# A new order of the work at the joints of layer 2's first turns, paired maxima in turn 3, and a later finish in the last turn

### What is the reference?

```python
# layer 0: group norm + SiLU, one head of 128, residual
out = silu(group_norm(x)); q, k, v = conv1x1(out) x3
x = x + conv1x1(softmax(q.T @ k * 128**-0.5) @ v)
# layer 1: channel gain from a pooled MLP, 4 heads of 32, softmax over keys m, values mixed over queries n
x = x * sigmoid(fc2(relu(fc1(mean(x))))) + x
att = softmax(einsum('bhnd,bhdm->bhnm', q, k) / sqrt(32))
o = einsum('bhdn,bhnm->bhdm', v, att)
x = o * sigmoid(conv1x1(o, gate_w)) + o
# layer 2: 8 heads of 16, residual
x = x + (softmax(Q @ K.T / 4) @ V) @ Wo + bo
# layer 3: group norm, 8 heads of 16, residual
x = x + w_proj @ (softmax(q.T @ k / 4) @ v) + b_proj
```

### What does the change do?

At the end of a turn of layer 1, TensorE now computes the next turn's second score tile (`second`) ahead of the last two mixes; ScalarE copies those mixes in the next turn, after its first exponential (turn 3) or its second (turn 4); the two gate products come three and four steps into the entry of turn 4, and one and three steps into that of turn 5; VectorE inverts turn 3's last row sums ahead of the last entry steps. Turn 3's maxima are made in pairs of banks (1, 2) and (3, 4), and one VectorE instruction reduces both banks to two columns. In the last turn the products of `spread_unit` and `out_half` are made in four strips of 32 rows, like the rest of that turn's, and the finish of image 0 starts 8 steps later and ends 12 points later. The ring slots of layers 2 and 3 are shifted by 4, so that the early exponentials find free ones.

```diff
--- before.py
+++ after.py
@@ -143,6 +143,9 @@
 
 FC1_AT, RELU_AT, FC2_AT, TANH_AT, GAIN_AT, SCALE_AT, EXCITE_STEPS = 1, 2, 4, 4, 5, 6, 9
 GATE_STEPS = 6
+
+LEFT_COPY = {2 * SLOTS - 1: 0, 2 * SLOTS: 1}
+GATE_AT = {2 * SLOTS: (3, 4), 2 * SLOTS + 1: (1, 3)}
 QK_STEPS = 2 * 4
 V_STEPS = 2 * 2
 WIDE_STEPS = 10
@@ -184,7 +187,7 @@
 
 LONE_FROM = (2 * STEPS[1] - LATE_POINTS[1]) // 2 + 2
 SPARE_POINTS = [8, 4, 8, 8]
-LAST_SPARE = 40
+LAST_SPARE, LAST_WAIT = 28, 8
 
 
 
@@ -216,7 +219,7 @@
 def ring_slot(n):
 
     first, end = SLOTS * STEPS[0], SLOTS * (STEPS[0] + STEPS[1])
-    return (n - first) % WIDE_RING if first <= n < end else n % RING
+    return (n - first) % WIDE_RING if first <= n < end else (n + (4 if n >= end else 0)) % RING
 
 
 def ring_users():
@@ -406,7 +409,7 @@
             for turn in range(TURNS):
                 layer, points = slot_layer(turn + 1)[1], POINTS[slot_layer(turn)[1]]
                 if turn == TURNS - 1:
-                    along = Alongside(finish(0), FINISH_STEPS, points - LAST_SPARE)
+                    along = Alongside(finish(0), LAST_WAIT + FINISH_STEPS, points - LAST_SPARE)
                 elif layer >= 2:
                     along = Alongside(enter(turn + 1), ENTER_STEPS[layer], points, AHEAD, LATE_POINTS[slot_layer(turn)[1]])
                 else:
@@ -550,6 +553,22 @@
                     ins.then_inc(S["beside_full"], 1)
                     yield from idle(2)
 
+            def use_max_pair():
+
+                t["max_tile"].next()
+                pairs = [pair for pair in ((1, 2), (3, 4)) if not reserved & set(pair)]
+                pair = min(pairs, key=lambda pair: max(free_at[i] for i in pair))
+                for i in pair:
+                    if last_reader[i]:
+                        name, n = last_reader[i]
+                        pe.wait_ge(S[name], t[name].value(n))
+                clock[0] += 1
+                for i in pair:
+                    last_reader[i], free_at[i] = ("max_taken", t["max_taken"].n + 1), clock[0] + MAX_HOLD
+                t["max_taken"].next()
+                max_at.append(side_ps[:, HALF:3 * HALF] if pair == (1, 2) else score_ps[1][:, :])
+                return [side[i] for i in pair]
+
             def use_max_bank(reader):
 
                 t["max_tile"].next()
@@ -586,12 +605,25 @@
                     max_tile(s, layer, tile)
                     yield
 
+            def max_pairs(s, layer):
+
+                for tile in range(0, AHEAD, 2):
+                    if shift_at(tile) is not None:
+                        turn_maxima(s, layer)
+                    u, i = divmod(tile, ROW_TILES[layer])
+                    h, c = 4 * (u // 2) + i // 8, 4 * (u % 2) + i // 2 % 4
+                    for bank_of, keys in zip(use_max_pair(), HALVES):
+                        ins = strips(bank_of, q_rows[s][0:SPLIT, h, chunk(c)], k_rows[s][0:SPLIT, h, keys])
+                    ins.then_inc(S["max_tile"], 1)
+                    yield from idle(2)
+
             def finish_mix(key, s, layer):
                 yield from idle(1 + DENOM_STEPS)
                 yield from spread_inverse(key, pick_b[:, :], 4)
                 yield from out_project(key, s, [w_out[layer][:, g, :] for g in range(QUADS)], 4)
 
             def finish(s):
+                yield from idle(LAST_WAIT)
                 yield from finish_mix(f"finish{s}", s, 3)
 
             mixes, bank_mixes = [0], [0]
@@ -618,13 +650,15 @@
                     t["rows_landed"].n += 2 * len(WIDE_TERMS)
                     yield from idle(WIDE_STEPS - V_STEPS + LAND_STEPS[1])
                 if layer == 2:
-
+                    at = GATE_AT[turn]
+                    yield from idle(at[0])
                     pe.wait_ge(S["mix_out"], t["mix_out"].value(mixes[0]))
                     for i, half in enumerate(HALVES):
                         beside = use_beside(turn, f"gate{i}")
                         tiling(turn)(beside, w["gate"], y[s][:, half]).then_inc(S["beside_full"], 1)
-                        yield from idle(2)
-                    yield from idle(GATE_STEPS - 4)
+                        if i == 0:
+                            yield from idle(at[1] - at[0])
+                    yield from idle(GATE_STEPS - at[1])
                     yield from project(turn, 2, xs[s])
                     t["rows_landed"].n += 2 * len(TERMS) + 1
                     yield from idle(SPLIT_STEPS - V_STEPS + LAND_STEPS[2])
@@ -637,7 +671,7 @@
                 if layer >= 2:
 
                     pe.wait_ge(S["rows_landed"], t["rows_landed"].so_far())
-                    yield from max_of_first_unit(s, layer)
+                    yield from (max_pairs if turn == CROWDED + 1 else max_of_first_unit)(s, layer)
 
 
             tile_0, row_tiles_done = [0], [0]
@@ -751,7 +785,7 @@
                 bank_free(c)
                 for h in range(4):
                     ins = pe.matmul(mix_ps[32 * h:32 * h + 32, :], v_pad[s][:, c, 4 * (u // 2) + h, :],
-                                    probs[:, (n - 1 + h // 2) % RING, HALVES[h % 2]], start=c == 0, stop=c == CH - 1,
+                                    ring(n - 1 + h // 2)[:, HALVES[h % 2]], start=c == 0, stop=c == CH - 1,
                                     tile_position=(0, 32 * h))
                 ins.then_inc(S["probs_used"], 2)
                 if c == CH - 1:
@@ -762,7 +796,7 @@
 
                 pe.wait_ge(S["mix_out"], t["mix_out"].value(MIXES - UNITS[3] + u + 1))
                 spread_at.append(take_side("spread_taken", u + 1, BESIDE_HOLD))
-                pe.matmul(spread_at[u], w["sums"], y[1][:, bank(u)], start=True, stop=True).then_inc(S["spread_full"], 1)
+                strips(spread_at[u], w["sums"], y[1][:, bank(u)]).then_inc(S["spread_full"], 1)
 
             def turn_denominators(u):
 
@@ -789,7 +823,7 @@
 
                 pe.wait_ge(S["unit_scaled"], t["unit_scaled"].value(2 * g + i + 1))
                 beside = use_beside("finish1", f"out{i}") if g == 0 else beside_at["finish1", f"out{i}"]
-                ins = pe.matmul(beside[:, :], w_out[3][:, g, :], y[1][:, bank(2 * g + i)], start=g == 0, stop=g == QUADS - 1)
+                ins = strips(beside, w_out[3][:, g, :], y[1][:, bank(2 * g + i)], g == 0, g == QUADS - 1)
                 if g == QUADS - 1:
                     ins.then_inc(S["beside_full"], 1)
 
@@ -801,6 +835,13 @@
                 if layer == 1:
                     pe.wait_ge(S["rows_landed"], t["rows_landed"].so_far())
                 scores(s, layer, 0, slot_layer(turn - 1)[1], first=first, alone=turn == CROWDED + 1)
+
+            def second(turn):
+
+                s, layer = slot_layer(turn + 1)
+                if turn == CROWDED:
+                    call_in_tile()
+                scores(s, layer, 1, 1, first=tile_0[0] + STEPS[1])
 
             def attention(turn, entry):
                 s, layer = slot_layer(turn)
@@ -823,11 +864,10 @@
                             lend_tile()
                         entry.turn()
                     alone = lone(turn, i + 1)
-                    if j < 2 and not last and not (late and j != alone):
-                        if turn == CROWDED + 1 and i == 0 and j == 0:
-                            call_in_tile()
+                    made = i == 0 and turn in LEFT_COPY
+                    if j < 2 and not last and not made and not (late and j != alone):
                         scores(s, layer, i + 1, slot_layer(turn - 1)[1], (0, 1) if late else [j], alone=alone)
-                    elif turn < TURNS - 1 and last and j == (L0_START[turn] if layer == 0 else int(alone)):
+                    elif turn < TURNS - 1 and last and not made and j == (L0_START[turn] if layer == 0 else int(alone)):
                         start(turn + 1, tile_0[0] + STEPS[layer])
                     if layer == 0:
                         if i and not last and j in (3, 5):
@@ -859,6 +899,7 @@
                 if layer == 0 and turn < SLOTS - 1:
                     mix0(s, 1, range(CH))
                 if layer == 1:
+                    second(turn)
                     for j in range(2):
                         mix1(CH - 1, j)
                     mixes[0] += 1
@@ -1292,6 +1336,10 @@
                     yield from split(turn, s, 3)
                     yield from idle(LAND_STEPS[3] + AHEAD)
 
+            def copy_left(turn):
+
+                copy_mix(slot_layer(turn - 1)[0], 1, UNITS[1] - 1, tile_0[0])
+
             def copy_mix(s, layer, u, tiles_done):
 
                 act.wait_ge(S["probs_used"], t["probs_used"].value(tiles_done))
@@ -1317,7 +1365,7 @@
                 for i in range(STEPS[layer]):
                     n = tile_0[0] + i
                     points = POINTS[layer] // STEPS[layer]
-                    if layer == 1:
+                    if layer == 1 and not (turn == CROWDED and i == 0):
                         for _ in range(points):
                             entry.turn()
                     if layer <= 1:
@@ -1329,10 +1377,14 @@
 
```

(30 more changed lines are left out.)

### What does the profiler show before the change?

How to read it: one execution, slowest core, us unless ns; L and a number is a source line. 1 busy time by engine, 2 the same in 40 slices (tenths; PEclk the granted TensorE clock), 3 DMA queues, 4 the chain that set the end, 5 groups by cost and what they waited for, 6 DMA issues and landing times.

```text
span 650.8 us, 15230 instructions; the slowest of 8 cores (646.2 to 650.8 us)
## 1 busy us (share of the span) xinstructions
PE 591.2 (91%) x6529; PEld 247.9 (38%) x6529; DVE 500.3 (77%) x915; ACT 424.9 (65%) x546; POOL 75.9 (12%) x82
## 2 busy tenths in 40 slices
PE   5889899988878788999999999999999999999896
PEld 4445455332422222534443334343334343334222
DVE  3553456776687996899999778999788999998551
ACT  3464456786793335787777678776668676677671
POOL 3000030030060000050000205000304100012000
PEclk9999999998996779999999999999999999999996
DMA  5000042034080000061000006200003400000000
GB/s 163 0 2 1 1 161 97 1 125 134 2 195 2 2 2 1 3 157 44 3 3 6 3 3 148 52 2 6 3 3 91 108 3 5 5 3 3 34 2 32
DMA packets 12551, 26.08 MB, mean 40 GB/s; under 512 B 2980, under 2 KB 3236, under 8 KB 12356
## 3 DMA queue, kind: packets, MB, share of 16 engines
q1 hardware_dynamic: 12196, 25.04, 13.9%
q10 hardware_dynamic: 288, 0.08, 0.1%
HBM read 2.65 MB, written 1.05 MB: 6 GB/s over the span
## 4 chain that ended last, share of the span: by engine, by line
PE 66%; DVE 16%; issue 7%; ACT 5%; POOL 3%; DMA 2%; ACTq 0%; DVEq 0%; POOLq 0%
PE side_ps L471 20%; PE mix_ps L753 14%; PE score_ps L471 14%; DVE row_max L1508 8%; PE side_ps L476 3%; PE mix_ps L721 3%; PE score_ps L682 3%; PE score_ps L678 2%; DVE probs L1643 2%; PE mix_ps L742 2%; ACT probs L1332 2%; ACT probs L1326 1%; PE side_ps L721 1%; PE side_ps L707 1%; DMA k_wide<-k_low 1%
## 5 line engine op out<-in xcount | busy, mean ns | idle before, releaser
L1508 DVE TENSOR_REDUCE row_max<-side_ps 128x1 f32<-128x512 f32 x489 | 306.7, 680 | 37.3 <-PE side_ps L471 33.8
L1332 ACT ACTIVATE probs<-score_ps 128x1024 f32<-128x1024 f32 x256 | 249.7, 1022 | 88.2 <-PE score_ps L471 88.0
L471 PE MATMUL side_ps<-k_wide,q_wide 96*32 96x512 bf16 x1956 | 195.7, 386 | 11.3 <-DVE row_max L1508 5.7
L471 PE MATMUL score_ps<-q_wide,k_wide 98*32 98x512 bf16 x2048 | 179.4, 380 | 3.1 <-ACT probs L1332 2.8
L753 PE MATMUL mix_ps<-probs,v_pad 128*32 128x512 f32 x1024 | 132.7, 592 | 0.8 <-ACT probs L1332 0.8
L1326 ACT ACTIVATE probs<-probs,row_shift 128x1024 f32<-128x1024 f32 x68 | 77.9, 1146 | 56.9 <-DVE probs L1643 56.5
L1643 DVE TENSOR_SCALAR_CACHE_REDUCE probs<-score_ps 128x1024 f32<-128x1024 f32 x68 | 82.4, 1217 | 25.1 <-PE score_ps L682 14.2
L471 PEld LDWEIGHTS side_ps<-k_wide,q_wide 96*32 96x32 bf16 x1956 | 54.2, 95 | 114.3 <-DVE row_max L1508 49.7
L471 PEld LDWEIGHTS score_ps<-q_wide,k_wide 98*32 98x32 bf16 x2048 | 57.5, 97 | 80.5 <-issue 33.8
L682 PE MATMUL score_ps<-k_wide,q_wide 128*128 128x512 f32 x128 | 56.5, 524 | 13.0 <-DVE probs L1643 10.4
L682 PEld LDWEIGHTS score_ps<-k_wide,q_wide 128*128 128x128 f32 x128 | 23.0, 210 | 49.2 <-DVE probs L1643 25.5
(11 more groups left out here) (172 smaller groups left out, 507.5 us busy)
## 6 DMA issues: line engine op xcount, KB each, us to landing
q_wide<-q_high SPq DMA_DIRECT2D x20, 256.0 KB
k_wide<-k_high SPq DMA_DIRECT2D x20, 256.0 KB
q_wide<-q_high SPq DMA_DIRECT2D x4, 512.0 KB
k_wide<-k_high SPq DMA_DIRECT2D x4, 512.0 KB
q_wide<-q SPq DMA_DIRECT2D x4, 512.0 KB
k_wide<-k SPq DMA_DIRECT2D x4, 512.0 KB
weights_sb<-weights SPq DMA_DIRECT2D x1, 1168.0 KB, 10.3
x_in<-x SPq DMA_DIRECT2D x2, 512.0 KB, 5.2
```

The source lines that it names most:

```text
L471: ins = pe.matmul(tile[rows, :], left[:, rows], right, start=start, stop=stop, tile_position=(0, 32 * strip))
L1332: act.activation(probs[:, n % RING, :], score_ps[n % 2][:, :], ACT.Exp, scale=SCALE[layer]).then_inc(S["probs_ready"], 1)
L1508: vec.tensor_reduce(row_max[s][:, i:i + 1], tile[:, :], AX.X, ALU.max).then_inc(S["max_taken"], 1)
```

### How fast was the old version?

| | |
|---|---|
| time, 3 runs | 652.83, 689.78, 708.96 us (median 689.78) |
| profiled execution | 652.59 us, span 650.8 us on the slowest core, clock 0.965 to 0.976 on all cores |
| busy over the span | PE 91%, DVE 77%, ACT 65%, POOL 12% |
| turn 3, about 163 to 246 us | late part with the maxima from 196 us |
| 208 to 216 us: busy of 8 us | PE 5.87, DVE 8.00, ACT 3.72, granted clock 0.83 |
| 200 to 208 us: busy of 8 us | PE 7.17, DVE 7.33, ACT 2.48, granted clock 0.60 |
| 232 to 240 us: busy of 8 us | PE 5.73, DVE 8.00, ACT 2.58, granted clock 0.82 |
| 248 to 256 us: busy of 8 us | PE 6.78, DVE 3.87, ACT 6.12, granted clock 1.00 |
| 264 to 272 us: busy of 8 us | PE 8.00, DVE 6.98, ACT 5.76, granted clock 1.00 |
| 600 to 610 us: busy of 10 us | PE 8.76, DVE 5.60, ACT 4.50, granted clock 1.00 |

### What did the forecast say?

The prediction took VectorE to bind in turn 3's second half, short waits at the two joints, TensorE from turn 4 in most stretches. Its terms, 1 + 2.2 + 1.3 + 0.7, about 5 us off 652.8, gave 647.8 us, range 642 to 654.

### Did it help?

Change in run time: -0.44%.

| | before | after |
|---|---|---|
| undisturbed runs, lowest to highest | 652.2 to 654.9 us | 649.1 to 653.3 us |
| their mean | 653.6 us | 650.8 us |
| ratio, with its 95% interval | | 0.9956 (0.9940 to 0.9971) |
| profiled execution | 652.59 us | 651.16 us |
| span of the slowest core | 650.8 us (core 5) | 649.4 us (core 1) |

The change made the kernel 2.9 us faster (1.9 to 3.9 us by the interval). Both kernels have runs of about 690 us and more, which are disturbed and left out of the ratio; that is why the 689.78 us given for before is no time to compare with.

What follows compares the result with a forecast made beforehand.

Steps and rivals of the forecast that it cites:

- Joint of turns 2 and 3: Between turns 2 and 3: only ScalarE gets shorter, by one exponential of about 1.1 us moved into idle time; counted 1 us.
- Joint of turns 3 and 4: Between turns 3 and 4: TensorE loses its copied-mix wait and about 1 us before the mixes; 2 to 2.5 us, summed as 2.2.
- Pairs of maxima: Late turn 3, bound by VectorE: 24 pairs replace 48 single maxima; 1.6 us saved in all, entered in the sum as 1.3.
- The wide instruction: Late turn 3: one VectorE instruction over 1024 elements saves about 0.07 us per pair where VectorE is full, 1.6 us in all.
- The coarser hand-over of banks: Late turn 3: handing over banks in pairs may eat part of the 1.6 us that the pairs save.
- What was feared, 0.4 us for each pair: Late turn 3: two pairs leave VectorE waiting for TensorE, 0.4 us more for each of 24 pairs; kernel ends at 657 us.
- Last turn: Last turn: finish moves from where TensorE is full to where ScalarE paces, residual wait goes, strips save tenths; counted 0.7 us.
- tenths: Last turn: the products made in strips save tenths of a us, within the 0.7 us counted for that turn.
- ScalarE paces it: Last turn: the finish moves out of a stretch where TensorE is full into one that ScalarE paces; part of 0.7 us.

### Why the prediction missed the size

The change made the kernel 2.9 us faster (ratio 0.9956, interval 0.9940 to 0.9971). The prediction said about 5 us, to 647.8 us. The direction and the range held, the size did not, and the sum was built of the wrong terms: 4.5 us of gain ahead of the last turn, where none was, and 0.7 us in the last turn, which gave 3.35 us. That the total fell within the range says little: the errors cancel in part, and the range of 642 to 654 us also holds no change at all. **The gain came from the last turn**: its tiles 8 to 63 took 78.7 us before and 75.3 us after, and a kernel with only the last turn's two edits had the changed kernel's ratio (0.9954). A tile here is one of ScalarE's exponentials, tile 31 the last of turn 3, and a stretch runs from one's start to another's, as the median over the eight cores unless a mean is named.

- **Joint of turns 2 and 3: 1 us forecast, 0.0 measured.** The prediction saw that the stretch ends on a chain (copy, gate, projection, split, transfer) and still counted one exponential of ScalarE as saved. It wasn't on that chain. The exponential did move into idle time, but the copy of turn 2's mixes, which starts the chain, came no earlier, and from the copy to the gated input it is 3.62 us as before (3.63). From turn 2's last exponential to turn 3's first maximum it is 35.5 us in both kernels; VectorE's idle time of 3.87 us only became one of 4.30 us behind the next tile.
- **Joint of turns 3 and 4: 2.2 us of gain forecast, about 0.65 us of loss measured.** The step that failed is adding up two waits of TensorE (one for the copied mix, one ahead of the mixes) as time that stays saved. In the stretch from turn 3's last exponential to tile 8 of turn 4 TensorE was idle 1.55 us in all, and that is the most that a new order could give while TensorE binds. After the change it was idle 1.97 us. The wait ahead of the mixes went (0.83 us on the core shown), but a wait of 0.51 us for exponentials came. The stretch fell from 20.6 to 19.7 us, which the longer stretch ahead of it took back: with the new order but single maxima it was 20.8 us, and from the first maximum to turn 4's tile 8 that kernel took 67.45 us against 66.8 us with the old order (means over 8 and 40 cores). The wait for the copied mix stayed (1.08, then 1.21 us), since the first maximum of turn 4 takes the bank that the copy frees, and the gate product comes right after it. That this order of banks is the cause is read from the code and the timeline; it was not tried.
- **Pairs of maxima: 1.3 us of gain forecast, about 0.3 us of loss measured, which is within the noise.** The term had two parts. The wide instruction was foreseen rightly in kind: reducing the pairs by two narrow instructions made the kernel's way from the first maximum to turn 4's tile 8 1.1 us longer (68.9 against 67.8 us), near the 1.6 us forecast. Consecutive maxima start 0.60 us apart with 512 elements and 1.14 us with 1024, so a pair saves 0.06 us. The Trainium skill, "Vector Engine (DVE) Microarchitecture Reference", Measured stream behaviour on trn2, puts about 75 ns on each instruction after overlap, beside a cost per column. The trace agrees: one instruction in place of two saves 0.06 us. The coarser hand-over of banks, two at a time between TensorE and VectorE, was named, but taken as a fraction: it costs 1.45 us (68.9 against 67.45 us with single maxima). VectorE's idle time in the late part is 3.7 us with pairs and 1.5 us with single maxima. What was feared, 0.4 us for each pair, did not come.
- **Last turn: 0.7 us forecast, 3.35 us measured.** This is the term that was mis-sized most, and in two ways. The later finish of image 0 (started 8 steps later, ended 12 points later) gave 2.35 us when done alone. The prediction named TensorE's wait of 1.24 us for the residual, which did go altogether, but took ScalarE to pace that stretch and counted 0.7 us for everything. It missed a second wait, of 1.20 us: VectorE's five small instructions for the inverse denominators ran right behind the three that negate the row maxima, where VectorE and TensorE are both full, and the maxima's banks stayed taken. With the finish started later the same five instructions cost TensorE 0.61 us, 0.59 us less. The two waits make up 1.8 of the 2.35 us; another 0.4 us is TensorE's own working time, and why it fell is not known. With only the start moved, tiles 8 to 16 fell from 12.3 to 10.9 us and 1.3 us of gain remained over the turn. The products made in four strips of 32, like their neighbours (1.23 us when done alone), were called tenths: a whole product between tiled ones costs TensorE 0.29 us more, once for each of four visits. About a third of that is lost ahead of it, a third between its two matmuls and a third behind it. The Trainium skill, "TensorEngine Tiling (Array Packing)", Key Properties, says: "Mode switching requires drain: Changing tiling mode (not just tile) drains the TensorE". The trace agrees: the 0.29 us is lost only around the change, since matmuls among their like start 0.43 us apart, whole ones as well as strips.
- **"ScalarE paces it" was wrong.** Between tiles 32 and 63 of the last turn ScalarE was idle 12.5 us before the change, and TensorE 2.5 us of 43.65. TensorE binds there, so each tenth that it saves counts; the strips took 1.2 us off TensorE's work and 1.2 us off the time.

The terms add up within the noise. From the first maximum to tile 8 of turn 4 the changed kernel takes 1.0 us more (66.8 us as a mean over 40 cores of kernels with the old order, 67.8 us with the change), the last turn 3.35 us less, together 2.35 us; the measured 2.9 us has an interval of 1.9 to 3.9 us. By the mean span of the eight cores, in place of the slowest, the changed kernel and the one with the last turn's two edits alone are both 3.4 us below the one before (649.1 to 649.3 us), so that the 1.0 us lost ahead of the last turn is seen in the stretches only.

What stays open: the kernels with the later finish alone, with its start alone, and with the strips alone were 4.2, 2.7 and 2.8 us faster than the one before, while their stretches account for 2.35, 1.3 and 1.2 us. Part of this is the draw of the slowest core: by the mean span of the eight cores they are 3.2, 1.6 and 2.6 us faster, which leaves the start alone accounted for and 0.8 and 1.4 us open for the other two. No stretch of their traces holds the rest.

### What carries over to other kernels?

An idle time that a new order fills is a gain only if what comes after it does not wait for the same thing: sum the idle time of the engine that binds over the whole stretch, and take that as the upper bound, before adding up single waits. Where two engines are both full, look for clumps of short instructions that serve something else, and place them apart; here 2.7 us of VectorE's time in one clump held TensorE up 1.2 us, and 0.6 us when split. Where TensorE binds, make a lone whole product in the tiling of its neighbours; each one here cost 0.29 us. When buffers are paired to save instructions, count the banks that are left to alternate: from four single banks to two pairs, the hand-over cost 1.45 us and the wide instruction saved 1.1 us.

### What did the runs show of the hardware?

The end of the kernel has three lengths. From the last exponential to the end a core takes 10.9 to 11.5, 12.3 to 12.8 or 14.0 to 14.2 us, in the 64 cores of the eight traces here; the third length is seen on one core each of three kernels, with the change and without. Core 0 and core 5 of the kernel before, same instructions:

```profile
641.79 1.08 PE L783 MATMUL side_ps<-weights_sb,inv 128*32 128x128 f32 x32
...
643.68 1.13 PE L792 MATMUL side_ps<-y_all,weights_sb 128*128 128x512 f32 x2 [0.81 <-DVE y_all L1501]
```

```profile
642.70 1.94 PE L783 MATMUL side_ps<-weights_sb,inv 128*32 128x128 f32 x32
...
645.45 2.08 PE L792 MATMUL side_ps<-y_all,weights_sb 128*128 128x512 f32 x2 [0.81 <-DVE y_all L1501]
```

And the stretch 642 to 651 us of the same two cores (span, busy of PE, PEld, DVE, ACT, POOL, granted clock, DMA):

```profile
642.00:651.00 9.00, 2.00 (x34) 0.90 (x26) 1.44 (x2) 0.00 (x0) 0.00 (x0) 0.90 0.08 29
```

```profile
642.00:651.00 9.00, 4.71 (x35) 1.89 (x34) 1.44 (x2) 0.00 (x0) 0.00 (x0) 0.50 0.08 29
```

Core 5's clock had fallen to 0.50, the lower of its two levels (1.2 of 2.4 GHz), and its last products take nearly double; core 0's had not yet when they ran. That costs up to 3.1 us on the path that ends the kernel, and it falls on some cores and not on others. The time of the kernel is that of its slowest core, so such draws move it by as much as the whole change did. In the late part of turn 3 the granted clock goes up and down between 0.50 and 1.00 in stretches of 8 us, in kernels with the old order and the new, and its stretch varies by over 2 us between cores.
